# A Mamba block and a ternary FFN on eight cores: no warming products, the first half batch of x by tiles, w_x in three transfers, the third FFN unit in another bank, the last unit by tiles

## The chip, the cores and the metric

The kernel runs on the 8 cores of one Trainium2 chip. Each core takes 2 of the 16 batches and all of the weights; no core waits for another. The metric is the device time of the slowest core in microseconds.

TensorE multiplies, VectorE (DVE), ScalarE (ACT) and GpSimd (POOL) do the rest, SyncE (SP) issues nearly all transfers. Each engine works through its own queue in order.

## The reference, cut to what matters

```
def mamba2(x):                                  # L0_attn_ref, without its residual
    z, xBC, dt = split(x @ in_proj_w.T)         # 512, 768, 8 columns
    xBC = silu(causal conv of width 4 over the rows of xBC, + conv_b)
    xs, B, C = split(xBC)                       # 512, 128, 128
    dt = softplus(dt + dt_bias); dA = exp(-dt * exp(A_log))
    for each row t:  S = dA_t * S + (xs_t * dt_t) B_t ;  y_t = S C_t     # 8 heads of 64
    y = (y + D * xs) * silu(z)
    y = y * rsqrt(mean(y * y) + 1e-5) * norm_w
    return y @ out_proj_w.T

u   = layernorm(x)                              # no gain, no bias
x1  = x + layernorm(u + mamba2(u))
f   = gelu(layernorm(x1) @ ternary(W1).T + b1) @ ternary(W2).T + b2
out = x1 + layernorm(f)
```

x is (16, 512, 256), all in float32. `ternary(w)` rounds w over its mean magnitude to -1, 0 or 1.

## The kernel before, in words

A core's 1024 rows are 8 tiles of 128 rows, t = 0 to 7, four to a batch. Two tiles are a unit (a half batch), n = 0 to 3. Float32 operands of most products are split into a high and a low part ("hi", "lo"), and each product is done with the parts.

The order of all work is the list `ORDER`: pairs of a step's name and its number. Every engine walks the whole list and issues the steps that it has a function for. So the list fixes the queue of each engine, and semaphores do the rest.

The head. SyncE issues `load_x(0)`, `load_x(1)`, w_x in two halves of three column blocks, w_z, w_dt, `load_x(2)`, `load_x(3)`, w1, w_out, w2, b2. ScalarE issues `cols` (biases and scales) as its first instruction. For unit n, `ln1` (VectorE: bn_stats and bn_aggr of two tiles, then the variance plus eps) is followed by `ln1 pow` (GpSimd: the power -1/2), `u` (VectorE), `uT` (TensorE: four transposes into bank pT), `uT hi` (ScalarE) and `uT lo` (VectorE). `w hi` (ScalarE) casts a part of w_x or w_z, `w lo` (GpSimd) makes its low part. `conv in 0` to `2` are the early products of the first unit with column blocks 0, 1 and 2, four products of 256 columns each; `conv in 3` and on finish a block. `tap0`, `tap1` and `taps` are the convolution. `softplus` and `dt in`, `dt` are the step sizes.

`warm` is a float32 product of 256 columns of a constant into bank pE, which nothing reads; the profile shows two matmul records for each. `warm 0` to `4` stand ahead of `uT 0`, `warm 5` between `uT 0` and `uT 1`. `softplus 1`, which writes in the same bank, waits until all six are done.

The tail. For unit n, `up` makes the hidden layer in four pieces i = 4n to 4n + 3, `gelu` (ScalarE) writes each into one of two buffers, `hidden hi` and `hidden lo` split it (both on VectorE for the last unit, as `hidden hi v` and `hidden lo v`), and `down` adds its products to the FFN's result. A gelu waits for the low part of the piece two before it, whose buffer it takes. The result of units 0, 1 and 2 stands in bank pD (the profile calls it pC), so `down 4n` starts with `bias2(n)`, which waits until the outputs of the unit before have been read out of it. The last unit has one bank for each tile, pD and pY. `ffn stats`, `ffn pow`, `ffn out` are the last layernorm; `ffn out` needs also `residual` (ScalarE). For the last unit, `ffn out` normalises both tiles in place and then adds x1 to both. `store` (SyncE) waits for its tile and issues its transfer. In `ORDER`, `store 7` stands ahead of `store 6`.

Of the kernel before, what the change touches and what calls it, by code (L numbers as in the profile page):

```python
# [31 lines left out]
WARMS = 6  # L32
# [68 lines left out]
    ("up", 8), ("hidden hi v", 12), ("gate square", 6), ("gate hi", 6), ("mask G", 6), ("hidden lo v", 12),
    ("gelu", 2), ("gelu", 3), ("up", 9), ("ffn out", 2), ("hidden hi", 2), ("hidden hi", 3), ("hidden hi v", 13),
    ("hidden lo v", 13), ("x state", 5), ("gate pow", 1), ("hidden hi v", 14), ("up", 10), ("up", 11),
    ("hidden lo v", 14), ("u2", 1), ("u2T hi", 1), ("gelu", 4), ("gelu", 5), ("gate hi", 7), ("hidden hi v", 15),
    ("x state", 6), ("gate pow", 2), ("hidden lo v", 15), ("skip", 6), ("attn pow", 1), ("hidden hi", 4),
# [1410 lines left out]
```

## Time and profile before

| | |
|---|---|
| median of 3 runs | 148.67 us (148.67 to 149.15) |
| the profiled execution's own time | 149.64 us |
| span of its slowest core, core 4 | 147.8 us (the cores: 145.5 to 147.8) |
| busy in core 4: TensorE, VectorE, ScalarE, GpSimd | 87%, 79%, 72%, 66% |
| loads | 5.03 MB read; the transfer engines are busy from 2 to 20 us |

The profile is of one execution. The span runs from the first to the last instruction of a core, and the execution's own time has a part that lies outside it. Times in the rows are microseconds from the start of the core's span. A step's line can be that of a helper, so tile names tell steps apart: wz_hi, w_f, uTh and others are also names of later contents of the same memory.

### The profile page before, as it was taken

The numbers are of one execution on the slowest core, as the hardware profiler recorded it, in microseconds if no ns is written. First come the engines' busy times: TensorE is split into PE (matmuls) and PEld (weight loads), VectorE is DVE, ScalarE is ACT, GpSimd is POOL, SyncE is SP. The second block draws the span as 40 slices with busy tenths as digits, with TensorE's granted clock in tenths as the row PEclk, the third lists the DMA queues.
The fourth block names the chain that finished last, engine by engine and source line by source line (L and its number), as shares of the span: only waits on it lengthen the run. The fifth ranks groups of instructions, "written<-read, shape, count | busy, mean of one in ns | idle before, by whom it ended". The sixth has DMA issues, their size and how long they took to land.

```text
span 147.8 us, 2987 instructions; the slowest of 8 cores (145.5 to 147.8 us)
## 1 busy us (share of the span) xinstructions
PE 128.1 (87%) x949; PEld 103.5 (70%) x949; DVE 117.4 (79%) x256; ACT 106.2 (72%) x201; POOL 97.5 (66%) x129
## 2 busy tenths in 40 slices
PE   7459999577979999999998989999999999998830
PEld 5238875364857765776874767799799998887820
DVE  0385796899947989999989999999998699464952
ACT  3048699996999899999977467673929947937500
POOL 7327699694197489499969966897875947605010
PEclk9955999987999999999999999999999999999995
DMA  3999920000000000000000000000000100200202
GB/s 97 213 274 340 320 118 0 0 7 2 0 0 2 0 4 0 0 0 4 0 0 0 7 2 4 0 0 0 4 0 0 51 25 2 71 0 2 75 1 71
DMA packets 3411, 6.27 MB, mean 42 GB/s; under 512 B 578, under 2 KB 2628, under 8 KB 3140
## 3 DMA queue, kind: packets, MB, share of 16 engines
q1 hardware_dynamic: 3252, 6.04, 13.4%
q8 instruction: 8, 0.13, 0.4%
q10 hardware_dynamic: 144, 0.04, 0.2%
q14 instruction: 7, 0.06, 0.1%
HBM read 5.03 MB, written 1.05 MB: 41 GB/s over the span
## 4 chain that ended last, share of the span: by engine, by line
PE 45%; issue 16%; ACT 14%; DVE 13%; POOL 4%; DMA 3%; DVEq 1%; POOLq 1%; ACTq 0%
PE pT L1228 6%; PE pZ L1403 6%; PE pC L1425 5%; PE pC L1454 5%; PE pZ L1300 5%; PE pY L1377 4%; DMA X<-x 3%; ACT L1024 3%; PE pC L1265 3%; DVE acc L755 3%; PE pE L1334 3%; ACT sz L1090 2%; PE pG L1365 2%; DVE ve L721 2%; PE pE L1386 2%
## 5 line engine op out<-in xcount | busy, mean ns | idle before, releaser
L1207 ACT ACTIVATE w_f<-pC,colp 128x256 f32<-128x256 f32 x32 | 13.2, 473 | 8.7 <-PE pC L1425 8.0
L755 DVE SCALAR_TENSOR_TENSOR acc<-pC,colp,acc 128x510 f32<-128x510 f32 (+2 forms) x24 | 16.5, 738 | 0.9 <-ACT xbc L1079 0.5
L1425 PE MATMUL pC<-wz_hi,w_t 128*128 128x256 f32 x64 | 16.4, 294 | 0.3 <-ACT w_f L1207 0.2
L1425 PE MATMUL pC<-wz_lo,w_t 128*128 128x256 f32 x64 | 15.7, 282 | 0.0
L1454 PE MATMUL pC<-w_t,uTh 128*128 128x256 f32 x56 | 14.3, 292 | 0.3 <-DVE uTl L971 0.3
L1454 PE MATMUL pC<-w_t,uTl 128*128 128x256 f32 x56 | 13.5, 278 | 0.0
L1425 PEld LDWEIGHTS pC<-wz_hi,w_t 128*128 128x128 f32 x64 | 12.1, 190 | 1.6 <-issue 0.9
L1024 ACT ACT_TABLE_LOAD x10 | 12.8, 1283 | 0.2
L601 POOL TENSOR_TENSOR acc<-acc,xbc 128x511 f32<-128x511 f32 x10 | 12.6, 1282 | 0.0
L544 POOL TENSOR_TENSOR rsf<-vef,mhalf 128x2 f32<-128x2 f32 x4 | 3.0, 751 | 14.5 <-DVE vef L721 14.5
L1265 PE MATMUL pC<-uTh,wx_hi 128*128 128x512 f32 (+1 forms) x28 | 10.8, 392 | 1.9 <-DVE acc L755 1.8
L1425 PEld LDWEIGHTS pC<-wz_lo,w_t 128*128 128x128 f32 x64 | 12.2, 191 | 0.0
L544 POOL TENSOR_TENSOR rs<-ve,mhalf 128x2 f32<-128x2 f32 x8 | 6.9, 868 | 7.5 <-DVE ve L721 7.3
L1135 ACT ACTIVATE R<-pE 128x512 f32<-128x512 f32 x16 | 9.6, 599 | 2.9 <-PE pE L1334 2.5
L1377 PEld LDWEIGHTS pY<-xtok,R 128*64 128x64 f32 x256 | 8.1, 138 | 4.2 <-DVE R L878 2.3
L1454 PEld LDWEIGHTS pC<-w_t,uTh 128*128 128x128 f32 x56 | 10.5, 188 | 0.8 <-DVE uTl L971 0.5
L625 POOL TENSOR_TENSOR drhs<-c_rhs,colp 64x512 fp32r<-64x512 f32 x8 | 9.9, 1249 | 1.6 <-DVE c_lhs L826 1.0
L878 DVE SCALAR_TENSOR_TENSOR R<-R,bg 128x1024 f32<-128x1024 f32 x8 | 10.9, 1363 | 0.0
L1454 PEld LDWEIGHTS pC<-w_t,uTl 128*128 128x128 f32 x56 | 10.5, 188 | 0.1
L971 DVE TENSOR_TENSOR uTl<-w_f,uTh 128x512 fp32r<-128x512 f32 x10 | 7.9, 787 | 3.0 <-ACT uTh L1216 2.9
L1265 PE MATMUL pC<-uTl,wx_hi 128*128 128x512 f32 (+1 forms) x28 | 10.2, 371 | 0.0
L1377 PE MATMUL pY<-xtok,R 128*64 128x64 f32 x256 | 9.2, 225 | 0.6 <-DVE wz_f L895 0.6
(196 smaller groups left out, 435.8 us busy)
## 6 DMA issues: line engine op xcount, KB each, us to landing
w_f<-w SPq DMA_DIRECT2D x2, 1024.0 KB, 13.6
X<-x SPq DMA_DIRECT2D x4, 256.0 KB, 6.8
out<-acc SPq DMA_DIRECT2D x8, 128.0 KB, 1.8
wx_f<-w_x SPq DMA_DIRECT2D x2, 384.0 KB, 6.9
wz_f<-w_z SPq DMA_DIRECT2D x1, 512.0 KB, 8.7
wout_f<-w_out SPq DMA_DIRECT2D x1, 512.0 KB, 13.1
colp<-cols ACTq DMA_DIRECT2D x1, 38.5 KB, 4.4
b2f<-b SPq DMA_DIRECT2D x2, 1.0 KB
```

What stands on the lines that cost most here:

```text
L544: nc.gpsimd.tensor_tensor(rs[:, J * n:J * n + J], ve[:, J * n:J * n + J], mhalf[:], ALU.pow).then_inc(done, 1)
L601: nc.gpsimd.tensor_tensor(acc[q % RING][:, 1:L], acc[q % RING][:, 1:L], xbc[q // CH][:, q % CH, 1:L], ALU.add).then_inc(tap1_added, 1)
L625: nc.gpsimd.tensor_tensor(drhs[0:HALF_ROWS, heads], c_rhs[:, g].bitcast(F32).unsqueeze(1).to_broadcast([HALF_ROWS, NH // 2, P]), hsel.unsq ...
L755: nc.vector.scalar_tensor_tensor(acc[q % RING][:, tap:L], conv_bank(q)[:, 0:L - tap], colp[:, w:w + 1], acc[q % RING][:, tap:L], ALU.mult, ...
L878: nc.vector.scalar_tensor_tensor(Rt, Rt, F32_MAX, bg[t % J][:, 1, :].unsqueeze(1).to_broadcast([P, NH, P]), ALU.min, ALU.mult).then_inc(mi ...
L1024: nc.scalar.preload_act_table_set(table)
L1135: nc.scalar.activation(R[:, t % TB, 4 * k:4 * k + 4, :], pE[:].rearrange("p (h t) -> p h t", h=4), ACT.Exp).then_inc(exp_half, 1)
L1207: nc.scalar.activation(hf[q % 2][:, c, :], pF[q % 2][:, c * HALF:(c + 1) * HALF], ACT.Gelu, bias=colp[:, m:m + 1]).then_inc(gelu_ready, 1)
L1265: nc.tensor.matmul(conv_bank(q)[:, half], wx_hi[:, m, c, :], part[:, c, cols], start=first, stop=False)
L1377: last = nc.tensor.matmul(pY[half, cols], R[:, t % TB, h, half], xtok[t % XTOKS][:, cols], start=True, stop=True)
L1425: last = nc.tensor.matmul(pF[q % 2][:, c2 * HALF:(c2 + 1) * HALF], w1_t[:, c, m * P:(m + 1) * P], part[n % 2][:, c, :], start=(c, k) == (0 ...
L1454: last = nc.tensor.matmul(f_out(n, j), part[:, c, j * P:(j + 1) * P], w2_t[:, c, :], start=False, stop=(c, j) in last_of_bank and part is hl)
```

## The change

- The six `warm` steps are gone, with their semaphore and the wait of `softplus 1` for it. The first half batch's tiles are loaded by two transfers, `x_first[0]` and `x_first[1]`. `ln1 first`, `ln1 pow first` and `u first` do ln1 and u of unit 0 one tile at a time.
- w_x comes in three transfers, of 1, 2 and 3 column blocks, each cast by a `w hi` of its own. `cols` is issued by SyncE, between the second and the third. In ScalarE's queue `w hi 0` and `w hi 1` stand ahead of `uT hi 1`.
- The FFN result of unit 2 is in bank pE. `bias2(2)` waits for all decays and states, the last users of that bank, and not for the outputs of unit 1; `bias2(3)` waits for the outputs of unit 1, and not of unit 2.
- The last unit has its own steps by tiles: `last stats`, `last pow`, `last center` (subtracts the mean in place) and `last out` (times the power, plus x1, in one instruction). `store 6` and `store 7` stand at the end of the list, in this order.
- All other steps keep their order in every queue.

```diff
 ORDER = [
-    ("add tap1", 11), ("warm", 0), ("ln1", 0), ("x state", 7), ("uT hi", 0), ("store", 1), ("warm", 1), ("tap1", 10),
-    ("u", 0), ("a log", 0), ("x state", 3), ("ln1", 1), ("ln1 pow", 0), ("ln1 pow", 1), ("w hi", 0), ("warm", 2),
-    ("warm", 3), ("warm", 4), ("scale state", 7), ("uT hi", 1), ("uT lo", 0), ("u", 1), ("uT lo", 1), ("store", 0),
-    ("w hi", 1), ("w hi", 2), ("w lo", 0), ("w lo", 1), ("uT", 0), ("ln1", 2), ("ln1", 3), ("warm", 5), ("tap0", 0),
+    ("add tap1", 11), ("ln1 first", 0), ("ln1 first", 1), ("x state", 7), ("uT hi", 0), ("store", 1), ("tap1", 10),
+    ("u first", 0), ("u first", 1), ("a log", 0), ("x state", 3), ("ln1", 1), ("ln1 pow first", 0),
+    ("ln1 pow first", 1), ("ln1 pow", 1), ("w hi", 0), ("w hi", 1), ("scale state", 7), ("uT hi", 1), ("uT lo", 0),
+    ("u", 1), ("uT lo", 1), ("store", 0), ("w hi", 2), ("w hi", 3), ("w lo", 0), ("w lo", 1), ("uT", 0), ("ln1", 2),
+    ("ln1", 3), ("tap0", 0), ("wdt lo", 0), ("u", 2), ("tap1", 11), ("taps", 0), ("uT", 1), ("u", 3), ("uT lo", 2),
...
-    ("decay", 14), ("store", 7), ("store", 6), ("skip", 4), ("skip", 5), ("hidden lo v", 9), ("down", 4),
+    ("decay", 14), ("skip", 4), ("skip", 5), ("hidden lo v", 9), ("down", 4), ("gate hi", 4), ("decay", 15),
...
-    ("ffn stats", 3), ("gelu", 10), ("hidden hi", 9), ("hidden hi", 10), ("u2", 3), ("down", 10), ("down", 11),
+    ("gelu", 9), ("residual", 1), ("hidden lo", 4), ("ln2 pow", 2), ("last stats", 0), ("last stats", 1),
+    ("last center", 0), ("last center", 1), ("gelu", 10), ("hidden hi", 9), ("hidden hi", 10), ("u2", 3),
...
-    ("up", 15), ("gate pow", 3), ("hidden lo", 6), ("attn pow", 3), ("ffn out", 3), ("ffn pow", 1), ("hidden lo", 8),
-    ("down", 14), ("down", 15), ("gelu", 15), ("ffn pow", 2), ("ffn pow", 3),
+    ("gelu", 13), ("up", 14), ("up", 15), ("gate pow", 3), ("hidden lo", 6), ("attn pow", 3), ("last out", 0),
+    ("last out", 1), ("ffn pow", 1), ("hidden lo", 8), ("down", 12), ("down", 13), ("residual", 2), ("gelu", 14),
+    ("ln2 pow", 3), ("residual", 3), ("hidden lo", 10), ("down", 14), ("down", 15), ("gelu", 15), ("ffn pow", 2),
+    ("last pow", 0), ("last pow", 1), ("store", 6), ("store", 7),
 ]
...
         def f_out(n, j):
 
-            return pD[:, j * DM:(j + 1) * DM] if n < UN - 1 else (pD, pY)[j][:, 0:DM]
+            bank_of = {UN - 1: (pD, pY)[j], UN - 2: pE}.get(n, pD)
+            return bank_of[:, 0:DM] if n == UN - 1 else bank_of[:, j * DM:(j + 1) * DM]
...
-            load_x(0)
+            for j in range(J):
+                load(X[:, j, :], xv[0, 0][:, j, :], x_first[j])
             load_x(1)
-            load(wx_f[:, 0:3], w_x[:, 0:3], w_ld["wx0"])
-            load(wx_f[:, 3:6], w_x[:, 3:6], w_ld["wx1"])
+            load(wx_f[:, 0:1], w_x[:, 0:1], w_ld["wx0"])
+            load(wx_f[:, 1:3], w_x[:, 1:3], w_ld["wx1"])
+            load(colp[:], cols, w_ld["cols"])
+            load(wx_f[:, 3:6], w_x[:, 3:6], w_ld["wx2"])
...
+            def ln1_pow_first(t):
+                pool.wait_ge(consts, 2)
+                pool.wait_ge(ln1_ve, t + 1)
+                nc.gpsimd.tensor_tensor(rs1[:, t:t + 1], ve1[:, t:t + 1], mhalf[:, 0:1],
+                                        ALU.pow).then_inc(ln1_rstd, 1)
...
+            def last_pow(j):
+
+                t = T - J + j
+                pool.wait_ge(lnf_ve, UN - 1 + j + 1)
+                nc.gpsimd.tensor_tensor(rsf[:, t:t + 1], vef[:, t:t + 1], mhalf[:, 0:1],
+                                        ALU.pow).then_inc(lnf_rstd, 1)
...
+            def ln1_first(t):
+
+                dve.wait_ge(x_first[t], 16)
+                nc.vector.bn_stats(st1[:, t, :], X[:, t, :])
+                dve.drain()
+                nc.vector.bn_aggr(mv1[:, t, :], st1[:, t, :]).then_inc(ln1_mv, 1)
+                dve.wait_ge(ln1_mv, t + 1)
+                nc.vector.tensor_scalar(ve1[:, t:t + 1], mv1[:, t, 1:2], EPS, None, ALU.add).then_inc(ln1_ve, 1)
+
+            def u_first(t):
+                dve.wait_ge(ln1_rstd, t + 1)
+                nc.vector.tensor_scalar(u[:, t, :], X[:, t, :], mv1[:, t, 0:1], rs1[:, t:t + 1], ALU.subtract,
+                                        ALU.mult).then_inc(u_ready, 1)
...
-                    dve.wait_ge(warm_ps, WARMS)
...
+            def last_stats(j):
+
+                t = T - J + j
+                dve.wait_ge(*((down_ps, 4 * UN) if j else (down_first, 1)))
+                nc.vector.bn_stats(stf[:, j, :], f_out(UN - 1, j))
+                dve.drain()
+                nc.vector.bn_aggr(mvf[:, t, :], stf[:, j, :]).then_inc(lnf_mv, 1)
+                dve.wait_ge(lnf_mv, t + 1)
+                nc.vector.tensor_scalar(vef[:, t:t + 1], mvf[:, t, 1:2], EPS, None, ALU.add).then_inc(lnf_ve, 1)
+
+            def last_center(j):
+                t = T - J + j
+                f = f_out(UN - 1, j)
+                dve.wait_ge(lnf_mv, t + 1)
+                nc.vector.tensor_scalar(f, f, mvf[:, t, 0:1], None, ALU.subtract).then_inc(f_centred, 1)
+
+            def last_out(j):
+                t = T - J + j
+                dve.wait_ge(f_centred, j + 1)
+                dve.wait_ge(lnf_rstd, UN - 1 + j + 1)
+                dve.wait_ge(res_ready, t + 1)
+                dve.wait_ge(xbc_ready, B * CH)
+                dve.wait_ge(out_st[t % OUTS], 16 * (t // OUTS))
+                nc.vector.scalar_tensor_tensor(ob[t % OUTS], f_out(UN - 1, j), rsf[:, t:t + 1], x1[UN - 1][:, j],
+                                               ALU.mult, ALU.add).then_inc(ob_ready, 1)
...
-            act.dma_start(colp[:], cols).then_inc(w_ld["cols"], 16)
...
-                act.wait_ge(w_ld[("wx0", "wx1", "wz")[n]], 16)
-                if n < 2:
-                    part = slice(3 * n, 3 * n + 3)
+                act.wait_ge(w_ld[("wx0", "wx1", "wx2", "wz")[n]], 16)
+                if n < 3:
+                    part = WX_PARTS[n]
...
-                pe.wait_ge(whi_ready, q // 3 + 1)
+                pe.wait_ge(whi_ready, whi_part(q))
...
-                need(pe, ob_ready, J * n)
+                if n < UN - 2:
+                    need(pe, ob_ready, J * n)
                 pe.wait_ge(taps_done, 2 * CH - 1)
                 pe.wait_ge(b2_ready, 1)
+                if n == UN - 2:
+                    pe.wait_ge(exp_half, 2 * T)
+                    pe.wait_ge(s_ready, states(T))
                 if n < UN - 1:
-                    nc.tensor.matmul(pD[:].rearrange("p (j d) -> p j d", j=J), ones_r[:],
+                    bank_of = pE if n == UN - 2 else pD
+                    nc.tensor.matmul(bank_of[:].rearrange("p (j d) -> p j d", j=J), ones_r[:],
                                      b2r[:].unsqueeze(1).to_broadcast([P, J, DM]), start=True, stop=False)
                     return
+                pe.wait_ge(ob_ready, J * (UN - 2))
```

## Rows read from the trace of the kernel before

**Rows 1.** Spans of all cores, with the mean granted TensorE clock.

```profile
core 4: 147.8 us, clock 0.954
...
core 6: 145.5 us, clock 0.992
core 7: 147.0 us, clock 0.976
```

**Rows 2.** Chain that ended last, core 4: start, length, what.

```profile
0.80 4.58 DMA X<-x
```

**Rows 3.** Timeline of VectorE in the head: start, length, instruction, idle before.

```profile
10.50 0.73 DVE L732 TENSOR_SCALAR u<-X,mv,rs 128x256 f32<-128x256 f32 x2
...
17.92 0.74 DVE L732 TENSOR_SCALAR u<-X,mv,rs 128x256 f32<-128x256 f32 x2 [0.90 <-POOL rs L544]
```

**Rows 4.** Timeline of TensorE in the head, core 4.

```profile
1.05 4.18 PE L1466 MATMUL pE<-ones 128*128 128x256 f32 x10 [1.05 <-POOL ones L519]
8.15 1.09 PE L1228 MATMUL pT<-ident,u 128*128 128x128 f32 x4 [2.91 <-DVE u L732]
9.03 1.06 PE L1466 MATMUL pE<-ones 128*128 128x256 f32 x2
11.05 1.09 PE L1228 MATMUL pT<-ident,u 128*128 128x128 f32 x4 [0.96 <-DVE u L732]
12.25 0.55 PE L1265 MATMUL pC<-uTh,wx_hi 128*128 128x256 f32 x1
12.60 0.41 PE L1265 MATMUL pC<-uTl,wx_hi 128*128 128x256 f32 x1
12.81 0.41 PE L1265 MATMUL pC<-uTh,wx_hi 128*128 128x256 f32 x1
```

**Rows 5.** Timeline of ScalarE in the head, core 4.

```profile
16.06 0.78 ACT L1069 ACTIVATE acc<-pC,colp 128x512 f32<-128x512 f32 x1 [1.63 <-PE pC L1283]
```

**Rows 6.** Timeline of GpSimd in the head, core 4.

```profile
12.18 3.63 POOL L581 TENSOR_TENSOR wx_lo<-wx_f,wx_hi 128x768 fp32r<-128x768 f32 x2 [1.83 <-ACT wx_hi L1039]
```

**Rows 7.** Busy time by stretches, core 4; last are clock, DMA share, GB/s.

```profile
0.00:2.90 2.90, 1.85 (x4) 1.51 (x5) 0.00 (x0) 1.28 (x1) 2.06 (x16) 1.00 0.25 53
0.00:3.50 3.50, 2.45 (x6) 2.00 (x7) 0.00 (x0) 1.28 (x1) 2.67 (x17) 1.00 0.34 81
```

**Rows 8.** GB/s in 40 equal slices of the span, from the page.

```profile
GB/s 97 213 274 340 320 118 0 0 7 2 0 0 2 0 4 0 0 0 4 0 0 0 7 2 4 0 0 0 4 0 0 51 25 2 71 0 2 75 1 71
```

**Rows 9.** The stretch 32 to 34 us of core 6, then of core 7.

```profile
32.00:34.00 2.00, 1.22 (x6) 0.71 (x5) 1.79 (x8) 1.95 (x5) 1.93 (x2) 1.00 0.01 4
...
32.00:34.00 2.00, 2.00 (x6) 1.15 (x4) 1.79 (x8) 0.62 (x2) 1.91 (x2) 0.50 0.00 0
```

**Rows 10.** Timeline of VectorE in the tail, core 4.

```profile
136.33 0.87 DVE L1002 SCALAR_TENSOR_TENSOR acc<-pC,rsf,w_f 128x256 f32<-128x256 f32 x2 [1.32 <-ACT w_f L1188]
137.12 0.42 DVE L966 CAST uTh<-w_f 128x512 fp32r<-128x512 f32 x1
...
141.23 0.43 DVE L714 BATCH_NORM_STATS2 stf<-pC 128x6 f32<-128x256 f32 x1 [0.83 <-PE pC L1454]
...
143.45 0.55 DVE L990 TENSOR_SCALAR pC<-pC,mvf,rsf 128x256 f32<-128x256 f32 x1 [0.81 <-POOL rsf L544]
143.91 0.54 DVE L990 TENSOR_SCALAR pY<-pY,mvf,rsf 128x256 f32<-128x256 f32 x1
...
144.69 0.41 DVE L996 TENSOR_TENSOR acc<-pY,w_f 128x256 f32<-128x256 f32 x1
```

**Rows 11.** Timeline of TensorE in the tail, core 4.

```profile
137.26 0.39 PE L1441 MATMUL pC<-b2r,ones_r 128*128 128x256 f32 x1 [1.15 <-DVE acc L1002]
...
137.60 0.28 PE L1454 MATMUL pC<-w_t,uTh 128*128 128x256 f32 x1
```

**Rows 12.** Timeline of GpSimd in the tail, core 4.

```profile
142.72 0.69 POOL L544 TENSOR_TENSOR rsf<-vef,mhalf 128x2 f32<-128x2 f32 x1 [7.18 <-DVE vef L721]
```

**Rows 13.** Issues of the stores at 140 to 148 us: min/median/max ns, first and last start.

```profile
L510 SPq DMA_DIRECT2D out<-acc x2: 333/382/432, 145.1 to 145.5; - x2
```

More of the change, by code:

```diff
@@ L16 @@
 FAR = -2.0 ** 100
+WX_PARTS = (slice(0, 1), slice(1, 3), slice(3, 6))
 F32_MAX = float(np.finfo(np.float32).max)
@@ L101 @@
[L101 to L105, printed above, removed]
@@ L106 @@
-    ("hidden hi", 5), ("mask G", 7), ("add inter", 6), ("gate square", 7), ("residual", 0), ("gelu", 6), ("gelu", 7),
-    ("down", 8), ("down", 9), ("skip", 7), ("hidden lo", 0), ("hidden hi", 6), ("u2T", 3), ("hidden hi", 7),
-    ("ln2 pow", 1), ("hidden lo", 2), ("add inter", 7), ("u2", 2), ("u2T hi", 2), ("gelu", 8), ("attn pow", 2),
-    ("ffn pow", 0), ("hidden hi", 8), ("gelu", 9), ("residual", 1), ("hidden lo", 4), ("ln2 pow", 2),
-    ("ffn stats", 3), ("gelu", 10), ("hidden hi", 9), ("hidden hi", 10), ("u2", 3), ("down", 10), ("down", 11),
@@ new lines @@
+    ("u2", 0), ("gate hi", 5), ("gate square", 5), ("down", 5), ("u2T", 2), ("B G copy", 7), ("down", 6),
+    ("add inter", 5), ("hidden lo v", 11), ("u2T hi", 0), ("u2T lo", 3), ("gelu", 0), ("gelu", 1), ("x token", 7),
+    ("down", 7), ("hidden hi", 0), ("hidden hi", 1), ("ffn stats", 2), ("ln2 pow", 0), ("up", 8), ("hidden hi v", 12),
+    ("gate square", 6), ("gate hi", 6), ("mask G", 6), ("hidden lo v", 12), ("gelu", 2), ("gelu", 3), ("up", 9),
+    ("ffn out", 2), ("hidden hi", 2), ("hidden hi", 3), ("hidden hi v", 13), ("hidden lo v", 13), ("x state", 5),
@@ new lines @@
+    ("gate pow", 1), ("hidden hi v", 14), ("up", 10), ("up", 11), ("hidden lo v", 14), ("u2", 1), ("u2T hi", 1),
+    ("gelu", 4), ("gelu", 5), ("gate hi", 7), ("hidden hi v", 15), ("x state", 6), ("gate pow", 2),
+    ("hidden lo v", 15), ("skip", 6), ("attn pow", 1), ("hidden hi", 4), ("hidden hi", 5), ("mask G", 7),
+    ("add inter", 6), ("gate square", 7), ("residual", 0), ("gelu", 6), ("gelu", 7), ("down", 8), ("down", 9),
+    ("skip", 7), ("hidden lo", 0), ("hidden hi", 6), ("u2T", 3), ("hidden hi", 7), ("ln2 pow", 1), ("hidden lo", 2),
@@ new lines @@
+    ("add inter", 7), ("u2", 2), ("u2T hi", 2), ("gelu", 8), ("attn pow", 2), ("ffn pow", 0), ("hidden hi", 8),
+    ("gelu", 9), ("residual", 1), ("hidden lo", 4), ("ln2 pow", 2), ("last stats", 0), ("last stats", 1),
+    ("last center", 0), ("last center", 1), ("gelu", 10), ("hidden hi", 9), ("hidden hi", 10), ("u2", 3),
+    ("down", 10), ("down", 11), ("gelu", 11), ("hidden hi", 11), ("u2T hi", 3), ("up", 12), ("up", 13), ("gelu", 12),
+    ("gelu", 13), ("up", 14), ("up", 15), ("gate pow", 3), ("hidden lo", 6), ("attn pow", 3), ("last out", 0),
@@ L455, in per_head, with whi_part @@
             return ap.unsqueeze(2).to_broadcast([P, NH, HD])
+        def whi_part(m):
+            return next(i + 1 for i, part in enumerate(WX_PARTS) if m < part.stop)
         def conv_bank(q):
@@ L1011, in _ @@
                  "ln2 stats": ln2_stats, "u2T lo": u2T_lo, "ffn stats": ffn_stats,
-                 "hidden hi v": hidden_hi, "hidden lo v": hidden_lo, "ffn out": ffn_out})
+                 "hidden hi v": hidden_hi, "hidden lo v": hidden_lo, "ffn out": ffn_out,
+                 "last stats": last_stats, "last center": last_center, "last out": last_out})
         @block.scalar
         def _(act):
-            act.dma_start(colp[:], cols).then_inc(w_ld["cols"], 16)
             loaded = [None]
```

72 lines of the change are left out of this document (21 added, 51 removed), and 9 rows, old and new, of the table ORDER.

## The prediction

> **What bounds the kernel now.** I began with the spans and granted clock of all cores [rows 1], because the slowest core sets the time. That is core 4, at 147.8 us. The profiled execution took 149.64 us, so 1.8 us lie outside its span; the median of the runs is 148.67, 1.0 below this execution. I work the change out in core 4's trace and subtract it from either number.
>
> Next came the chain that ended last [rows 2]. It opens with a DMA: the first half batch of x (256 KB) is issued at 0.80 and lands 4.58 us later, and nothing on VectorE can begin sooner. From there the work passes through ln1, a power on GpSimd, u, the transposes, uT hi and uT lo, one after another, until the first conv product at 12.25 [rows 3 to 6]. The middle, from about 20 to 136 us, has no edit that moves an instruction in any queue; it starts earlier or later as the head tells it. The tail is serial again: last product, statistics, power, normalise, add, store [rows 10, 12, 13].
>
> The clock matters as well. In core 4 the four transposes of uT 0 take 1.09 us, and the early conv products take 0.41 each and start 0.21 apart [rows 4], while a product of the same size in the down stage takes 0.28 [rows 11]. The first is the lower level, 1.2 GHz, the second the upper, 2.4. So from 8.15 to 14.9 the kernel's real work ran at the lower level, although five warming products had run from 1.05 to 5.23.
>
> **The change, part by part.**
>
> *Warming products.* Six are removed (12 matmul records). The trace says that they bought nothing here: the clock that they raised was gone before uT 0, after an idle 2.91 us, and the twelve early conv products were slow all the same. The first five lie wholly under the wait for x; the sixth follows uT 0 and is over before uT 1 starts [rows 4]. Cost and gain: zero. The lower bound is a loss of 0.15 us on cores whose uT 0 was still fast; core 4 has none of that to lose. The upper bound is zero, as nothing waited for them but softplus 1, much later.
> The Trainium skill ("TensorE: Matmul & The Clock Gate", Part 1: The HAM clock gate) says that the lower clock is the default and activity releases it. Taken alone this speaks against removing them; by it the early products would lose speed. The trace shows that they had none to lose.
>
> *x by tiles.* Each half is 128 KB. From the start of the span to 2.9 us the engines moved 53 x 2.9 = 154 KB, to 3.5 us 81 x 3.5 = 284 KB [rows 7]. So 128 KB pass about 0.6 us before 256 KB, and I take the first tile to land 0.55 us earlier (4.85), the second with the old time or 0.1 later. Bounds: no gain at all if the landing is mostly fixed latency; 1.8 us if half of everything after the first bytes (about 1.75) is saved. The second tile caps that.
> Now VectorE. One tile's block is one bn_stats 0.43, a gap of 0.08, one aggregate 0.17, one add of eps; the next block can start 0.80 after its own start (from [rows 10, 12]: 0.43 for the first, then aggregate and eps before the power starts). Block 0: 4.85 to 5.7. Power 0 from 5.9 to at most 6.6. Block 1: 5.7 to 6.6; power 1 from 6.8 to 7.5. u 0 at 6.65, u 1 from 7.53 to 7.95. The last two transposes then run 8.09 to 8.75 (0.21 + 0.45 at the lower clock) against 9.24 before: 0.5 earlier. A power on one column where two took 0.7 may be cheaper; I take no gain from it. ln1 of the next half starts 0.4 earlier, its power ends at 9.97, uT lo 0 ends at 10.1, u 1 starts at 10.02 against 10.50, uT 1 at 10.57 against 11.05, the conv products at 11.75 against 12.25.
>
> *w_x in three transfers, cols on SyncE.* The casts 768 + 768 become 256 + 512 + 768. The first now comes after cast uT hi 0, the table load 1.28 and a log, so at 10.8, ready at 11.15, the second at 11.7. The products wait for uT 1 (until 11.66) in their queue, so the finer wait on w_x buys nothing, and the extra instruction (about 0.1 us) is hidden. GpSimd's w lo 0 needs both: 11.75 against 12.18 [rows 6]. Three more issues at 0.47 each put 1.4 us onto SyncE's queue, in front of x 2, x 3, w1, w_out and w2. They are hidden by the backlog of the engines, which are busy to 20 us. What if cols (38.5 KB of small rows) lands late? It follows 896 KB, which pass at about 6.3 us by the page's rates (slices of 3.7 us at 97 and 213 GB/s, [rows 8]); a log needs it at 10.7. Price without cover: microsecond for microsecond.
>
> *From there to the body.* The products start 0.5 earlier. If the clock rises at the same moment as before, half of it is lost, because the extra stretch runs at half rate; if the rise moves with the work, all 0.5 stays. I take 0.4. ScalarE's tap0 0, at 16.06, waits for the fourth conv group [rows 5], the casts of w_dt, GpSimd's low part and power 2 follow, and then u 2 at 17.92 [rows 3], which had 0.90 us of idle ahead of it. So the shift passes through.
>
> *Third unit in pE.* down 8 no longer waits for the outputs of unit 1, and down 12 no longer for those of unit 2. The second wait is a visible 1.15 us of TensorE [rows 11]. But its neighbour tells where it goes: down 13 needs hidden hi v 13 and hidden lo v 13, which stand behind ffn out 2 in VectorE's queue and start at 137.12 [rows 10], as before. down 12 will start at 136.1 and end at 137.3, then TensorE waits until about 138.3. gelu 15 waits for the same low part, and down 15 follows from it. Gain: zero. Bounds: 0 and 1.15. The new wait on all decays and states holds long before.
>
> *Last unit by tiles.* Before: bn_stats at 141.23, power 142.72, first normalise 143.45, last add ends 145.10, and both stores are issued after that, store 7 first, at 145.1 and 145.5 [rows 10, 12, 13]. After: two blocks of 0.80 from 141.23 to 142.83; two centrings at 0.46, which hide the powers (0.69 each, ready 142.9 and 143.7), to 143.75; then the fused output: 0.40 to the next, 0.47 long, so tile 6 is ready at 144.2 and tile 7 at 144.6. Store 6 issues at 144.2, store 7 at about 144.6, against 145.5 for the second issue before. Gain 0.9: 0.5 from VectorE, 0.4 from the order of the stores. Bounds: 0.6 if each centring takes longer than normalising did, 1.1.
>
> Sum: 0.4 + 0.9 = 1.3 us. The profiled execution goes to 148.3, the median to 147.4.
> The Trainium skill ("DMA: Bandwidth & Descriptors", Rules for kernel authors) asks for many small transfers to be joined. By that rule the split of x would bring nothing; this is the first rival.
>
> **The rivals.**
> 1. *The head gives nothing.* The first tile lands when the whole half did. Then everything is a serial block later: the last transposes end 4.85 + 3.90 = 8.75 in my working, so with a landing at 5.40 they end at 9.3 against 9.24. For it: a lone landing after the bytes have passed takes over 1.5 us (284 KB by 3.5, landing at 5.40). Against: fewer bytes per engine. Only the tail is left: 148.67 - 0.9 = 147.8.
> 2. *The bank's 1.15 us is real*, on top: 146.3. Against: VectorE's queue order, as above.
> 3. *A low clock less.* Cores 2, 4 and 7 have a second stretch at the lower level near 31 to 35 us, core 6 has not [rows 1, 9]. Core 7 ended 1.5 us after core 6; I put 1.2 to 1.5 of that down to the stretch, which comes after a thin stretch of TensorE at 26 to 30. If no core meets it: 147.4 - 1.2 = 146.2. Nothing in the change removes the thin stretch.
> 4. *A low clock more: slower.* Without the warming products the slowest core gets its clock later in the head and the second stretch too, or a third one where TensorE now waits between down 12 and down 13. One more stretch costs 1.2 to 1.5 (cores 7 and 6); it decides only where a core has two more than today: 147.4 + 2.7 = 150.1. With one more it is 148.7, no change. Against: the head's products already ran low in all cores.
>
> **How the numbers follow.** Forecast 147.4: 0.47. Rival 1 at 147.8: 0.20. Rival 2: 0.05. Rival 3: 0.10. Rival 4: 0.13 with one more stretch (148.7), 0.05 with two. What this kernel's measurement can tell from no change is about 0.5%, 0.74 us. Below 147.93: the forecast, most of rival 1 (0.14 of it), rivals 2 and 3: 0.76. Within: 0.18. Above 149.4: 0.06. The range goes from the part of rival 3 nearest to the forecast, 146.5, to just short of one more low stretch, 148.4.
>
> **What would show it.** In core 4: first bn_stats near 4.85; first conv product near 11.75; a wait of TensorE not before down 12 but before down 13; hidden hi v 13 still right behind ffn out 2; tail from last bn_stats to last output 3.4 us instead of 3.9; the two store issues half a microsecond apart, tile 6 first. I am wrong if the first tile lands after 5.2, if cols holds a log, or if the slowest core's low-clock stretches differ in number.

## The result, and the profile after

The changed kernel runs in 146.45, 146.87 and 147.46 us beside 148.67 to 149.15 of the kernel before; the ratio is 0.9868, 95% interval 0.9819 to 0.9918. Two further executions, of 154.8 us, in which a die ran at a granted clock of 0.82 to 0.90, are left out, and so are executions of that kind of every other kernel. The change makes the kernel 1.3%, or 2.0 us, faster, where I had forecast 1.3 us (a ratio of 0.991). The middle execution lies inside the range of 146.5 to 148.4 and near its better end.

The spans and granted clock of the kernel after. [Rows 1] had 147.8 for the slowest core and clocks down to 0.954; no core is below 0.988 now.

```profile
core 1: 143.6 us, clock 1.000
core 2: 144.2 us, clock 0.988
...
core 5: 144.6 us, clock 0.989
core 6: 143.4 us, clock 0.990
```

Slowest core to slowest core (before core 4, after core 5) the span is 3.2 us shorter: 1.45 up to u 2 (17.92 to 16.47), 1.06 from u 2 to the last unit's first bn_stats (123.31 to 122.25), 0.73 from there to the end. The middle is no edit's own gain: the bank changes nothing there, as shown below, and core 4 had met a stretch at the lower clock near 32 us, which the cores 2 and 7 met too, and in the profiled execution after no core met one.

VectorE in the head, core 5 after, against [rows 3]: start, length, instruction, idle before.

```profile
2.88 0.43 DVE L746 BATCH_NORM_STATS2 st<-X 128x6 f32<-128x256 f32 x1 [2.88 <-DMA X<-x]
...
4.59 0.43 DVE L746 BATCH_NORM_STATS2 st<-X 128x6 f32<-128x256 f32 x1 [0.84 <-DMA X<-x]
...
8.65 0.73 DVE L765 TENSOR_SCALAR u<-X,mv,rs 128x256 f32<-128x256 f32 x2
...
16.47 0.41 DVE L765 TENSOR_SCALAR u<-X,mv,rs 128x256 f32<-128x256 f32 x1 [1.09 <-POOL rs L580]
```

TensorE in the head, core 5 after, against [rows 4].

```profile
5.93 1.46 PE L1269 MATMUL pT<-ident,u 128*128 128x128 f32 x4 [5.93 <-DVE u L754]
9.20 1.08 PE L1269 MATMUL pT<-ident,u 128*128 128x128 f32 x4 [1.81 <-DVE u L765]
9.97 0.55 PE L1306 MATMUL pC<-uTh,wx_hi 128*128 128x256 f32 x1
...
15.01 0.36 PE L1306 MATMUL pC<-uTl,wx_hi 128*128 128x256 f32 x1
```

The first tile landed at 2.88 and the second at 4.59, where I had 4.85 and 5.4. The first conv product starts 2.28 us earlier. But the products run at 0.21 us apart, the lower level, until 15.1; before they did so until 14.9. So the clock rose at the same moment as before, 5.2 us after the first conv product instead of 2.65, and of 2.28 us only 1.45 arrive at u 2. TensorE has no pause between 9.97 and 15.2 us, so the rate alone takes the rest.

GpSimd in the head, core 5 after. The first power has its input at 3.75, but stands behind the constants in the queue until 4.34: a new floor of the head. On no core did uT 0 start before 5.48.

```profile
4.08 0.28 POOL L547 TENSOR_SCALAR_AFFINE_SELECT tri<-tri 128x128 f32<-128x128 f32 x1
4.34 0.55 POOL L575 TENSOR_TENSOR rs<-ve,mhalf 128x1 f32<-128x1 f32 x1
5.61 0.59 POOL L575 TENSOR_TENSOR rs<-ve,mhalf 128x1 f32<-128x1 f32 x1 [0.72 <-DVE ve L750]
```

VectorE in the tail, core 5 after, against [rows 10].

```profile
133.82 0.88 DVE L1044 SCALAR_TENSOR_TENSOR acc<-pE,rsf,w_f 128x256 f32<-128x256 f32 x2 [1.32 <-ACT w_f L1229]
134.62 0.42 DVE L998 CAST uTh<-w_f 128x512 fp32r<-128x512 f32 x1
...
138.72 0.43 DVE L1015 BATCH_NORM_STATS2 stf<-pC 128x6 f32<-128x256 f32 x1 [0.83 <-PE pC L1502]
...
140.30 0.48 DVE L1025 TENSOR_SCALAR pC<-pC,mvf 128x256 f32<-128x256 f32 x1
140.69 0.48 DVE L1025 TENSOR_SCALAR pY<-pY,mvf 128x256 f32<-128x256 f32 x1
141.08 0.47 DVE L1034 SCALAR_TENSOR_TENSOR acc<-pC,rsf,w_f 128x256 f32<-128x256 f32 x1
141.47 0.47 DVE L1034 SCALAR_TENSOR_TENSOR acc<-pY,rsf,w_f 128x256 f32<-128x256 f32 x1
```

TensorE in the tail, core 5 after, against [rows 11]: down 12 waits for nothing, and the same wait (1.05 against 1.15) stands before down 13.

```profile
133.44 0.28 PE L1489 MATMUL pC<-b2r,ones_r 128*128 128x256 f32 x1
...
135.81 0.39 PE L1502 MATMUL pC<-w_t,uTh 128*128 128x256 f32 x1 [1.05 <-DVE uTl L1003]
```

GpSimd's powers of the last unit, against [rows 12], and then the issues of the two stores, against [rows 13] (min/median/max ns, first and last start).

```profile
139.68 0.55 POOL L709 TENSOR_TENSOR rsf<-vef,mhalf 128x1 f32<-128x1 f32 x1 [6.65 <-DVE vef L1019]
140.46 0.55 POOL L709 TENSOR_TENSOR rsf<-vef,mhalf 128x1 f32<-128x1 f32 x1 [0.23 <-DVE vef L1019]
```

```profile
L519 SPq DMA_DIRECT2D out<-acc x2: 333/374/415, 141.6 to 142.0; - x2
```

From the last bn_stats to the last output it is 141.94 - 138.72 = 3.22 us; before it was 3.87, and I had worked out 3.4.

### The profile page after: what moved, and what is told of

It reads as the page before. It is cut to its first block, busy times and chain, and to the rows that moved or that the text cites. A ratio compares the mean times of both kernels' runs of the same rounds, so it can differ in the third digit from the quotient of the medians.

```text
span 144.6 us, 2971 instructions; the slowest of 8 cores (143.4 to 144.6 us)
## 1 busy us (share of the span) xinstructions
PE 122.7 (85%) x937; PEld 99.9 (69%) x937; DVE 117.2 (81%) x258; ACT 106.1 (73%) x202; POOL 98.9 (68%) x131
## 3 DMA queue, kind: packets, MB, share of 16 engines
HBM read 5.03 MB, written 1.05 MB: 42 GB/s over the span
## 4 chain that ended last, share of the span: by engine, by line
PE 49%; ACT 19%; issue 12%; DVE 10%; POOL 4%; DMA 2%; DVEq 1%; POOLq 0%; SPq 0%; ACTq 0%
PE pC L1502 7%; PE pZ L1445 6%; PE pC L1467 5%; PE pT L1269 5%; PE pC L1306 5%; PE pZ L1341 4%; PE pY L1419 4%; ACT L1065 3%; ACT R L1094 3%; PE pE L1375 3%; ACT sz L1131 2%; PE pG L1407 2%; DMA X<-x 2%; ACT xbc L1120 2%; PE pC L1324 2%
## 5 line engine op out<-in xcount | busy, mean ns | idle before, releaser
L1306 PE MATMUL pC<-uTh,wx_hi 128*128 128x512 f32 (+1 forms) x28 | 11.5, 412 | 1.8 <-DVE acc L788 1.8
L1502 PE MATMUL pC<-w_t,uTh 128*128 128x256 f32 x40 | 10.3, 293 | 1.1 <-DVE uTl L1003 1.1
L1306 PE MATMUL pC<-uTl,wx_hi 128*128 128x512 f32 (+1 forms) x28 | 10.9, 390 | 0.0
L1269 PE MATMUL pT<-ident,u 128*128 128x128 f32 x16 | 3.7, 356 | 7.8 <-DVE u L754 5.9
L1110 ACT ACTIVATE acc<-pC,colp 128x512 f32<-128x512 f32 x11 | 8.3, 777 | 2.4 <-PE pC L1324 2.4
L1502 PE MATMUL pC<-w_t,uTl 128*128 128x256 f32 x40 | 9.7, 278 | 0.0
L676 POOL TENSOR_TENSOR wx_f<-wx_f 128x512 f32<-128x512 f32 x6 | 9.5, 1590 | 0.1
L1445 PE MATMUL pZ<-wout_hi,wx_hi 128*128 128x256 f32 x32 | 9.4, 292 | 0.0
```

The source lines that it names most:

```text
L1269: return nc.tensor.matmul(dst, src, ident[:], is_transpose=True, start=True, stop=True)
L1306: nc.tensor.matmul(conv_bank(q)[:, half], wx_hi[:, m, c, :], part[:, c, cols], start=first, stop=False)
L1445: last = nc.tensor.matmul(pP[:, j * DM:(j + 1) * DM], part[t % J][:, c, :], w[:, c, :], start=(c, k) == (0, 0), stop=(c, k) == (KI - 1, 2))
L1502: last = nc.tensor.matmul(f_out(n, j), part[:, c, j * P:(j + 1) * P], w2_t[:, c, :], start=False, stop=(c, j) in last_of_bank and part is hl)
```

## The experiments

Twelve kernels, run in three sets beside the kernel before (median 149.2 us in each; 148.9 beside the changed kernel). The changed kernel has three executions behind its numbers, the others three to twelve. The slowest of eight cores is a noisy measure of an edit of a few tenths, so beside the ratio stands the mean over all cores and all the executions compared of the span.

| kernel | ratio to before, 95% interval | mean core span, us |
|---|---|---|
| before | 1 | 146.4 |
| changed | 0.9868 (0.9819 to 0.9918) | 144.07 |
| changed, x in one load | 0.9846 (0.9796 to 0.9896) | 144.17 |
| changed, cols on ScalarE | 0.9851 (0.9807 to 0.9895) | 143.84 |
| changed, both of these | 0.9871 (0.9839 to 0.9903) | 144.56 |
| changed, warming back | 0.9933 (0.9901 to 0.9965) | 144.84 |
| changed, unit 2 in pD | 0.9877 (0.9848 to 0.9905) | 144.16 |
| before, no warming | 0.9999 (0.9985 to 1.0013) | 146.59 |
| before, new tail only | 0.9928 (0.9906 to 0.9951) | 145.39 |
| before, stores in order | 0.9981 (0.9967 to 0.9995) | 146.03 |
| changed, new order | 0.9812 (0.9780 to 0.9845) | 143.30 |
| new order, unit 2 in pD | 0.9933 (0.9904 to 0.9962) | 144.83 |
| changed, full new order | 0.9781 (0.9745 to 0.9817) | 142.62 |
| full new order, w_out early | 0.9752 (0.9721 to 0.9782) | 142.52 |

**The first loads.** x in one load:

```diff
-            for j in range(J):
-                load(X[:, j, :], xv[0, 0][:, j, :], x_first[j])
+            load(X[:, 0:J, :], xv[0, 0], x_first[0])
```

> The kernel after, with the first half batch of x in one transfer of 256 KB again; the steps stay by tiles, and cols stays behind the second part of w_x. In the kernel after the first tile landed at 2.8 to 3.4 us on the eight cores and the second at 3.7 to 4.8, against 4.5 to 5.4 for the whole before. Theory A (the landing goes by the bytes of its own transfer, and the split is what brought it forward): the first bn_stats starts at 4.3 to 5.4 on all cores, and the first conv product of the slowest core 1.0 to 2.0 later than after (about 11 to 12); time 0.6 to 1.5 us above the kernel after. Theory B (the landing was late because cols, issued by ScalarE, shared the engines): the first bn_stats starts at 3.4 to 4.0 and the time is within 0.5 us of the kernel after.

cols on ScalarE:

```diff
-            load(colp[:], cols, w_ld["cols"])
...
+            act.dma_start(colp[:], cols).then_inc(w_ld["cols"], 16)
```

> The kernel after, with cols issued by ScalarE as its first instruction again. Theory A: the first tile still lands at 2.8 to 3.4, the second at 3.7 to 4.8; time within 0.3 us of the kernel after. Theory B: the first tile lands 0.5 to 1.5 later on the worst cores, because 38.5 KB of small rows stand between its packets, and the first conv product moves as much.

Both edits:

> The changed kernel with both edits of the first loads undone together: the first half batch of x in one transfer of 256 KB, and cols issued by ScalarE again, first of all. Each of the two alone cost nothing (ratios 0.9846 and 0.9851 to the kernel before, the changed kernel 0.9868). Theory: each covers for the other. With cols away from x the whole lands at 3.5 to 4.6; with both undone it should land as in the kernel before, at 4.5 to 5.4, and the first conv product of the slowest cores should come 0.7 to 1.2 us later than in the changed kernel. Ratio to the kernel before 0.991 to 0.994. Rival: the first landing is noise between cores and executions and sets nothing, because GpSimd's constants hold the first power until about 4.3 us in any case; ratio 0.986.

Neither edit alone costs anything. The landings tell why. First VectorE of the kernel with one load, core 0 (its cores: 3.5 to 4.6), then of the kernel with both undone, core 4 (4.2 to 5.3, as before the change).

```profile
3.79 0.43 DVE L745 BATCH_NORM_STATS2 st<-X 128x6 f32<-128x256 f32 x1 [3.79 <-DMA X<-x]
```

```profile
4.91 0.43 DVE L744 BATCH_NORM_STATS2 st<-X 128x6 f32<-128x256 f32 x1 [4.91 <-DMA X<-x]
```

The same 256 KB land about 1.0 us earlier (means of eight cores, 3.84 and 4.84) when the 38.5 KB of cols are not issued beside them. With x in two loads the place of cols matters less: with it on ScalarE the first tile starts 0.3 us later (3.05 and 3.35 on average), the second at 4.2 either way. (The second of these profiles is of an execution of 149.1 us, in which core 5 got its second half batch of x only at 8.3.) So each edit covers for the other, as the theory had it. In time the theory missed: 0.9871, not 0.991 to 0.994. The head's u 2 is 0.9 us later on average than in the changed kernel, the mean span 0.5, and the slowest core does not show it beyond the interval.

A part of the loss is hidden by something else. In both runs with cols on ScalarE the stretch from hidden hi v 12 to the last bn_stats takes 7.07 to 7.09 us on all cores, and in the changed kernel 7.36 to 7.38: ffn out 2 waits 1.04 us for `residual` there, and not 1.32. The edit touches nothing in that stretch, the kernel before has cols on ScalarE too and takes 7.37, and the cause stays open. Without these 0.28 us the two edits together would cost about 0.8 us of mean span, an estimate from 0.5 and 0.28. The Trainium skill ("DMA: Bandwidth & Descriptors", Rules for kernel authors) asks to coalesce small transfers; the runs agree that two loads are no better than one, once cols is out of the way.

**The warming products.** All six `warm` steps put back into the changed kernel, and in another run taken out of the kernel before and nothing else.

```diff
-    ("store", 0), ... ("w lo", 1), ("uT", 0),
+    ("store", 0), ... ("w lo", 1), ("warm", 0), ("warm", 1), ("warm", 2), ("warm", 3), ("warm", 4), ("uT", 0),
...
+    ("u", 2), ("tap1", 11), ("taps", 0), ("warm", 5), ("uT", 1), ("u", 3), ("uT lo", 2), ("conv in", 0),
```

> The kernel after, with the six warming products and the wait of softplus 1 back: five ahead of uT 0, one between uT 0 and uT 1. Theory A (they raise the clock too early, it is low again before the conv products): most early conv products still take 0.41 us, the clock rises for good at 13 to 16 us as after, time within 0.4 us of the kernel after. Rival (with x landing at 3 us the idle time after the warming products is now short, and the clock stays up): the early conv products take 0.28 us on most cores and the time is 0.5 to 1.5 us below the kernel after. Loss: five products last until 5.2 to 5.7, so the first transposes, at 5.9 after, are not held up.

> The kernel before with its six warming products and the wait for them taken out, nothing else. With them put back into the kernel after, the ratio to before rose from 0.987 to 0.993, although the early products ran faster. Theory A (in the kernel before they buy nothing and cost nothing, as the prediction had it): ratio 0.997 to 1.003, the slowest core's last bn_stats within 0.4 us of 141.2. Theory B (they cost time here too, through low-clock stretches near 30 us that follow an early rise): ratio 0.990 to 0.995, and fewer cores than the 3 of 8 show such a stretch.

In the kernel before they are worth nothing: 0.9999. In the changed kernel they do raise the clock for real work (TensorE, core 5: the two pairs of transposes of uT 0 in 0.41 and 0.44 us instead of 0.66 and 0.69), and u 2 comes 0.9 us earlier on average. Yet the kernel is not faster, as the rival had it, nor the same: 0.9933 against 0.9868. The two intervals overlap between 0.9901 and 0.9918, so the 0.7% is at the edge of the noise. That it is a loss is backed by the two kernels of the first loads, run in the same set without warming products, at 0.9846 and 0.9851.

```profile
5.85 0.41 PE L1273 MATMUL pT<-ident,u 128*128 128x128 f32 x2 [0.64 <-DVE u L757]
6.61 0.44 PE L1273 MATMUL pT<-ident,u 128*128 128x128 f32 x2 [0.36 <-DVE u L757]
```

By the Trainium skill ("TensorE: Matmul & The Clock Gate", Part 1: The HAM clock gate) activity releases the clock; these rows agree, and the time shows that this alone is not worth having. Three of its cores (0, 1 and 5) meet a stretch at the lower clock after 28 us and end at 144.9 to 145.1. Cores 2, 3 and 6, whose clock is up from uT 1 on and stays so, end at 143.6 to 143.8. Core 4 ends at 144.9 without such a stretch, so the stretch is not all of it; the last experiment comes back to this core. Stretch 29 to 31.5 us of core 5 and of core 2: TensorE is busy throughout in both, with 8 products at 0.50 and 13 at 1.00.

```profile
29.00:31.50 2.50, 2.50 (x8) 2.02 (x8) 2.20 (x9) 2.13 (x4) 2.50 (x3) 0.50 0.03 7
```

```profile
29.00:31.50 2.50, 2.50 (x13) 1.84 (x11) 2.19 (x10) 2.18 (x4) 2.50 (x3) 1.00 0.04 7
```

I counted the eight cores of all fourteen profiled executions. Where the clock's last rise in the head came less than 3.0 us ahead of u 2, none of 69 cores met the later stretch; where it came earlier, 19 of 43 did. Four cores of the kernel before are of the second kind and one core of the changed kernel. What the late clock of the changed kernel costs in the head, it seems to return there. This is a count over kernels and not a test, and the 3.0 us were chosen after looking. It does not go one way either: of the nine cores whose last rise came more than 3.8 us ahead of u 2, one met the stretch. I have no run that sets the moment of the rise by itself, so that warming products cost time through the later stretch is not shown.

**The third unit's bank.** First undone alone, then two orders of VectorE's and ScalarE's queues with the bank kept, and the first of them with unit 2 back in pD.

```diff
-            bank_of = {UN - 1: (pD, pY)[j], UN - 2: pE}.get(n, pD)
+            bank_of = {UN - 1: (pD, pY)[j]}.get(n, pD)
...
-                pe.wait_ge(ob_ready, J * (UN - 2))
+                pe.wait_ge(ob_ready, J * (UN - 1))
```

> The kernel after, with the third FFN unit in the first bank again and its waits for outputs back. Theory (VectorE's queue takes the bank's gain): TensorE waits about 1.1 us before down 12 and not before down 13; the last bn_stats start as long after hidden hi v 13 as after (4.1 us); time within 0.2 us of the kernel after. Rival (the bank's wait is on the path): 0.5 to 1.1 us slower than after.

New order:

```diff
-    ("ffn out", 2), ("hidden hi", 2), ("hidden hi", 3), ("hidden hi v", 13), ("hidden lo v", 13), ("x state", 5),
+    ("hidden hi v", 13), ("hidden lo v", 13), ("ffn out", 2), ("hidden hi", 2), ("hidden hi", 3), ("x state", 5),
...
-    ("residual", 2), ("gelu", 14), ("ln2 pow", 3), ("residual", 3), ... ("gelu", 15),
+    ("gelu", 14), ("residual", 2), ("ln2 pow", 3), ("gelu", 15), ("residual", 3),
```

> The changed kernel with the queues of the last two units in another order and nothing else: hidden hi v 13 and hidden lo v 13 stand ahead of ffn out 2 in VectorE's queue, gelu 14 ahead of residual 2 and gelu 15 ahead of residual 3 in ScalarE's. Theory: the third unit's own bank is worth nothing in the changed kernel because ffn out 2 stands in front of the split of piece 13; with the split in front, TensorE's wait before down 13 shrinks and the tail starts 0.5 to 1.1 us earlier. Ratio 0.979 to 0.984 to the kernel before. Rival: ffn out 2 only moves behind something else that the last pieces need, and the time stays that of the changed kernel, 0.987.

> The same order of the last two units as in the run beside it, but the third unit's FFN result back in the bank of the others, so that down 12 waits for ffn out 2 again. Theory: with this order the bank is worth something, since down 12 now waits for an ffn out 2 that stands behind the split of piece 13. So this run should be 0.5 to 1.2 us slower than the run with the new bank, ratio 0.986 to 0.990 to the kernel before. Rival: the bank is worth nothing in any order; both runs within 0.2% of one another.

Full new order: ffn out 2 stands behind hidden lo v 15, the gelus as above.

> The kernel after with the outputs of unit 2 (ffn out 2) moved in VectorE's queue behind hidden lo v 15, gelu 14 moved ahead of residual 2 and gelu 15 ahead of residual 3 in ScalarE's queue. Theory (the bank of unit 2 gives nothing in the kernel after because VectorE does ffn out 2 ahead of hidden hi v 13): hidden hi v 13 starts right behind hidden lo v 12, TensorE's wait before down 13 goes, and the last products end 1.2 to 1.9 us earlier than after, counted from up 12; ratio to before 0.974 to 0.980. Rival (the FFN's last pieces are bound by ScalarE's gelus or by TensorE, not by VectorE's order): 0.5 us or less, ratio 0.983 or above.

TensorE before down 12, core 4 of three kernels: the changed kernel with unit 2 in pD, the new order with the bank, the new order with pD.

```profile
134.26 0.36 PE L1486 MATMUL pC<-b2r,ones_r 128*128 128x256 f32 x1 [1.35 <-DVE acc L1044]
```

```profile
132.82 0.28 PE L1489 MATMUL pC<-b2r,ones_r 128*128 128x256 f32 x1
```

```profile
133.97 0.36 PE L1486 MATMUL pC<-b2r,ones_r 128*128 128x256 f32 x1 [1.85 <-DVE acc L1044]
```

In the changed kernel's order the bank is worth nothing: 0.9877 without, 0.9868 with, mean spans 0.1 us apart. In the new order the two kernels are 1.2% apart (0.9933 without, 0.9812 with; 1.5 us of mean span), more than I expected. Not all of that is the bank. The stretch that the bank can touch, from hidden hi v 12 to the last bn_stats, is the same on all eight cores of a kernel within 0.06 us. It takes 7.37 us before, in the changed kernel, and in the changed kernel with pD; in the new order 6.80 with the bank and 7.81 without. VectorE, core 4 of the new order with the bank, then with pD:

```profile
130.73 0.43 DVE L998 CAST uTh<-w_f 128x512 fp32r<-128x512 f32 x1 [0.54 <-ACT w_f L1248]
...
137.53 0.43 DVE L1015 BATCH_NORM_STATS2 stf<-pC 128x6 f32<-128x256 f32 x1 [0.83 <-PE pC L1502]
```

```profile
129.87 0.43 DVE L998 CAST uTh<-w_f 128x512 fp32r<-128x512 f32 x1 [0.54 <-ACT w_f L1248]
...
137.68 0.43 DVE L1015 BATCH_NORM_STATS2 stf<-pC 128x6 f32<-128x256 f32 x1 [1.83 <-PE pC L1499]
```

So the bank is worth 1.0 us there, inside the 0.5 to 1.2 that I expected. The remaining 0.5 lies outside it. In the profiled executions two cores with pD met a low-clock stretch near 30 us and none with the bank did; whether the edit has a part in that is not shown. Without the bank the new order is even a loss (7.81 against 7.37), since down 12 then waits for an ffn out 2 that stands further back. Bank and order are one edit in two halves, and the change made the half that gives nothing alone. The order moves VectorE's split and ScalarE's gelus at once; no run parts these two.

VectorE in the full new order, core 4: each split follows its gelu within 0.4 us, and ffn out 2 fills the wait for the last product, which had been 0.83 us idle.

```profile
131.24 0.42 DVE L998 CAST uTh<-w_f 128x512 fp32r<-128x512 f32 x1
...
132.57 0.43 DVE L998 CAST uTh<-w_f 128x512 fp32r<-128x512 f32 x1 [0.18 <-ACT w_f L1248]
...
134.09 0.43 DVE L998 CAST uTh<-w_f 128x512 fp32r<-128x512 f32 x1 [0.37 <-ACT w_f L1248]
...
135.17 0.87 DVE L1044 SCALAR_TENSOR_TENSOR acc<-pE,rsf,w_f 128x256 f32<-128x256 f32 x2
136.08 0.43 DVE L1015 BATCH_NORM_STATS2 stf<-pC 128x6 f32<-128x256 f32 x1
```

The stretch from hidden hi v 12 to the last bn_stats takes 5.91 us here, 1.46 less than in the changed kernel and within the 1.2 to 1.9 expected. This version beats both kernels: 145.8 us.

**The tail.** The kernel before with the last unit by tiles and the stores in order, and with the stores in order only. The part that both share:

```diff
-    ("decay", 14), ("store", 7), ("store", 6), ("skip", 4),
+    ("decay", 14), ("skip", 4),
...
+    ("store", 6), ("store", 7),
```

> The kernel before with the last unit by tiles and stores 6 and 7 in that order; the rest is before. Theory: from the first bn_stats of the last unit to the end of the span 5.5 to 5.9 us against 6.6 to 7.1 before, on every core; ratio 0.992 to 0.995 (0.9 us by the prediction, 1.1 by the traces of the kernel after). Rival: the tail is worth 0.7 or less, ratio 0.995 or above.

> The kernel before with store 6 issued ahead of store 7 and nothing else. Theory: the tile of store 6 is ready 0.33 us earlier, so its issue (0.33 to 0.43 us) overlaps the last add; the last issue starts 0.3 to 0.4 earlier and the tail from the first bn_stats to the end is 6.2 to 6.4 us; ratio 0.997 to 0.998. Rival (the end is the completion of the transfers, not their issue): no change of the tail.

The whole tail is worth 0.72%, 1.07 us, of which the order of the stores is 0.28 us. From the last bn_stats to the end the cores take 5.5 to 6.0 us with it, 6.2 to 6.6 with the stores alone, 6.6 to 7.1 before.

**The loads behind the head.** The faster head runs into the next loads. In the changed kernel all eight cores wait for x 2 (0.85 to 2.2 us; four did in the kernel before, 0.5 to 1.0), and GpSimd waits for w_out on five. GpSimd, core 4:

```profile
20.44 1.94 POOL L605 TENSOR_SCALAR wout_f<-wout_f,colp 128x256 f32<-128x256 f32 x4 [0.91 <-DMA wout_f<-w_out]
```

In the full new order w_out is loaded ahead of w1:

```diff
+            load(wout_f[:], w_out, w_ld["wout"])
             load(w1_f[:], w1, w_ld["w1"])
-            load(wout_f[:], w_out, w_ld["wout"])
```

> The fastest version so far (ffn out 2 behind the last split, gelu 14 and 15 ahead of the residuals; ratio 0.9781) with w_out loaded ahead of w1. Theory: with the faster head GpSimd reaches the scaling of w_out near 19 us and waits 0.9 to 1.9 us for its load, which was the last but one; 1 MB earlier the wait is gone and up to 0.5 us of it reaches the end: ratio 0.975 to 0.978. Rival: GpSimd's wait costs nothing, since others set the pace there, or the thin stretch of TensorE only moves: 0.978 to 0.980; and if w1 late holds its own preparation, slower.

The wait is gone on all cores (seven of eight had it, 0.4 to 1.7 us). It was mostly hidden by other work: from u 2 to the last bn_stats the cores at the upper clock take 120.5 to 120.9 us with and without it. The exception is the slowest core of the run without the edit, core 2, at 143.7 us: it got x 2 and w_out latest and took 121.4. VectorE, then GpSimd, of that core:

```profile
13.67 0.75 DVE L733 BATCH_NORM_STATS2 st<-X 128x6 f32<-128x256 f32 x2 [2.26 <-DMA X<-x]
...
15.44 0.75 DVE L733 BATCH_NORM_STATS2 st<-X 128x6 f32<-128x256 f32 x2 [0.49 <-DMA X<-x]
```

```profile
20.46 2.03 POOL L605 TENSOR_SCALAR wout_f<-wout_f,colp 128x256 f32<-128x256 f32 x4 [1.65 <-DMA wout_f<-w_out]
```

The time with the edit is the lowest of all, 145.2 us, and the mean of the slowest spans falls from 144.05 to 143.50, but the mean over all cores by 0.1 only, and the intervals overlap. A gain of this edit is not shown.

What a late load costs this core can be read further. Its second tile pair, x 3, is so late that u 2 starts beside GpSimd's casts, and takes 1.63 us for the two tiles and not 0.74. VectorE and GpSimd of core 2:

```profile
16.63 1.63 DVE L765 TENSOR_SCALAR u<-X,mv,rs 128x256 f32<-128x256 f32 x2
```

```profile
17.12 0.99 POOL L570 CAST drhs<-drhs 128x896 fp32r<-128x896 f32 x1
```

Seven of the 112 profiled cores have a u 2 of 1.4 to 1.7 us, each beside this cast, and they take 115.4 to 116.0 us from u 2 to hidden hi v 12. The 86 others without a low-clock stretch take 114.4 to 115.3, 114.7 on average. Core 4 of the kernel with warming back is one of the seven. So a load that is late enough costs about 0.9 us by this meeting. That is read from the traces of six kernels; no run makes x 3 late on purpose.

## Why the prediction was right in sign and short in size

- *Warming products, zero.* Right for the kernel before (0.9999). What I did not see: beside the faster head they seem to cost up to 0.7%. In core 4 of the kernel before the clock that they raised was gone before the real work; on cores 0, 1, 3 and 5 it reached uT 0 and no further.
- *x by tiles, first tile 0.55 us earlier.* This step failed. The first tile landed at 2.88 and not at 4.85, the second at 4.59, and the first conv product started at 9.97 and not at 11.75. I took the gain from the bytes that pass, and asked of cols only whether it could be late; its place beside x was 1.0 us of the landing of 256 KB. With cols moved, the split gives nothing on top (one load: 0.9846). With cols left beside x, the split alone brings the first tile to 3.35 and the second to 4.2, so bytes passed were the wrong measure for it too.
- *"The finer wait on w_x buys nothing".* Wrong. I set the end of uT 1 as the limit of the first conv product. ScalarE of the kernel before, core 4, shows another:

```profile
11.29 0.81 ACT L1039 CAST wx_hi<-wx_f 128x768 fp32r<-128x768 f32 x1
12.17 0.59 ACT L1058 CAST uTh<-pT 128x512 fp32r<-128x512 f32 x1
```

The product starts at 12.25, 1.20 us after the start of uT 1 and just behind the end of the first of these casts (11.29 + 0.81 = 12.10). On all eight cores of the kernel before it starts 0.14 to 0.15 us behind that end, and 0.9 or 1.2 us after uT 1. With the cast in parts it starts 0.77 us after uT 1 (9.20 to 9.97; 0.74 to 0.78 on all cores), and 0.77 also with the first loads undone, TensorE, core 4 of that kernel:

```profile
10.36 1.09 PE L1269 MATMUL pT<-ident,u 128*128 128x128 f32 x4 [1.81 <-DVE u L763]
11.13 0.55 PE L1306 MATMUL pC<-uTh,wx_hi 128*128 128x256 f32 x1
```

- *Three more issues ahead of x 2 and x 3, hidden.* Not quite: all eight cores wait for x 2 now, since the head is earlier and the load is not. I had named this cover only for the time of the kernel before.
- *From there to the body, 0.4 us.* Mis-sized, by the two terms above: u 2 starts 1.1 us earlier on the mean of the eight cores (17.55 to 16.43), 1.45 on the slowest. The doubt that I had named in this step came true: the clock rose where it had risen, and 0.83 of 2.28 us went there.
- *Bank, zero.* Right with its reason, VectorE's queue: undone it changes nothing (7.37 us either way), and with ffn out 2 moved it is worth 1.0 us.
- *Last unit, 0.9.* 1.07 measured; the parts were 0.5 and 0.4, and are about 0.8 and 0.28. A power on one column took 0.55, not 0.69, and the centrings start 0.39 apart, not 0.46.
- *Rivals.* The head did give something, so the first fell; the second fell with the bank. The third, a low clock less, is what the two profiled executions show in the middle (1.06 us of core to core), and part of the size. The fourth did not come. Of my own signs of being wrong one is there: the slowest core's low-clock stretches differ in number.

The range held, but not by my sum. The tail's term was right in kind and near in size. The head gained more than twice its term, through a landing that I had put 1 to 2 us too late. And the sum had no term for fewer low-clock stretches. No run shows that the edits bring these, so that part of the size may be luck.

In the two profiled executions the mean core span falls by 2.65 us. Of this 1.12 lies ahead of u 2 and 0.48 between u 2 and hidden hi v 12, where three cores before and none after meet a low-clock stretch. Nothing comes from there to the last bn_stats, and 1.04 behind it. Undoing the first loads costs 0.89 of the 1.12 at u 2; the other 0.23 is the w_x casts, ln1 and u by tiles and the absent warming products together, and no run parts them.

## What to carry to other kernels

When a wait is taken away or a buffer set free, look at the queue of the engine that serves the next instruction: a free bank paid nothing until the work standing in front of its customer had moved, and then 1.0 us. Before calling a finer wait useless, find what ends last ahead of its first user; here it was a cast that a row of ScalarE showed and I had not put beside the product's start. A small load on another queue beside the first load was not free here. To size an edit of one microsecond, measure the stretch that it can touch on every core; the time of the slowest core mixes it with the clock.

## What the hardware showed that I had not expected

- 38.5 KB of small rows, issued by another engine at the same time, delay the landing of 256 KB by 1.0 us (means 3.84 and 4.84); of two loads of 128 KB they delay the first by 0.3 (3.05 and 3.35) and the second not at all.
- Warming products that work did not make this kernel faster: the clock is up from 4 to 7 us, u 2 comes 0.9 us earlier, and three of eight cores drop to 1.2 GHz near 29 us. One such stretch costs 1.3 to 1.6 us from u 2 to the last unit (123.3 to 123.5 against 121.9 to 122.0 in the kernel before).
- VectorE's u of two tiles took 1.4 to 1.7 us beside GpSimd's cast of 128x896, and 0.74 to 0.83 where the two did not overlap.
- A power of one column took 0.54 to 0.59 us on GpSimd in 31 of 32 cases of the changed kernel, of two columns mostly 0.69 to 0.79.
